# K and Q low parts: all taken by GpSimd, and ahead of its spread copy

## The edit

GpSimd now takes the low part ahead of the spread copy in each step. In the head, the six K and Q units go the same way as the later ones: ScalarE writes high part and `kq`, GpSimd subtracts, behind `rstd(1)`; VectorE's six subtractions there are gone. The counts of `kq_low` start with the head's units.

```diff
@@ gpsimd
             rstd(1)
+            for k, u in enumerate(HEAD_KQ):
+                kq_rest(HEAD_START[u][0], int(HEAD_START[u][1]), 0, k)
             pool.wait_ge(b_loaded, 3 * 16)
...
-                    if not (first and s == 0):
-                        repeat(c * SLOTS + s - 1, (s - 1) % 2)
                     done = unit_in(c, first, last, s - 1)
                     if done and done[0] in "KQ":
                         kq_rest(done[0], done[1], 1 - half, kq_before(c, s - 1))
+                    if not (first and s == 0):
+                        repeat(c * SLOTS + s - 1, (s - 1) % 2)
...
                     if last and s == 3:
-                        pool.wait_ge(kq_low, (CHUNKS - 1) * KQ_FULL + 2)
                         nc.gpsimd.memset(kq[:, 0:P], 1.0).then_inc(ones_made, 1)
@@ scalar, keep
                 nc.scalar.activation(to, bank[:, :], ACT.Identity, bias=bias[:, i:i + 1])
-                act.wait_ge(kq_low, k - KQ0)
+                act.wait_ge(kq_low, k)
                 nc.scalar.activation(kq[:, :], bank[:, :], ACT.Identity, bias=bias[:, i:i + 1]).then_inc(kq_full, 1)
@@ scalar, head
-            for u in HEAD_KQ:
-                kind, i = HEAD_START[u][0], int(HEAD_START[u][1])
-                act.wait_ge(unit_done, u + 1)
-                to, _ = kq_parts(kind, i, 0)
-                bias = bias_q if kind == "Q" else bias_k
-                nc.scalar.activation(to, head_bank[u % 4][:, :], ACT.Identity, bias=bias[:, i:i + 1]).then_inc(kq_full, 1)
+            for k, u in enumerate(HEAD_KQ):
+                name = HEAD_START[u]
+                keep(name[0], int(name[1]), u, 0, k, head_bank[u % 4])
@@ vector, head
-            dve.wait_ge(b_loaded, 3 * 16)
-            for k, u in enumerate(HEAD_KQ):
-                kind, i = HEAD_START[u][0], int(HEAD_START[u][1])
-                if (kind, i) == ("K", 3):
-                    dve.wait_ge(x_loaded, 2 * 16)
-                    for j in range(CB):
-                        block_stats(j, 1)
-                hi, lo = kq_parts(kind, i, 0)
-                bias = bias_q if kind == "Q" else bias_k
-                dve.wait_ge(kq_full, k + 1)
-                nc.vector.scalar_tensor_tensor(out=lo, in0=head_bank[u % 4][:, :], scalar=bias[:, i:i + 1],
-                                               in1=hi.bitcast(F32), op0=ALU.add, op1=ALU.subtract).then_inc(unit_free, 1)
+            dve.wait_ge(x_loaded, 2 * 16)
+            for j in range(CB):
+                block_stats(j, 1)
@@ tensor
             pe.wait_ge(unit_free, len(HEAD_START))
+            pe.wait_ge(kq_low, len(HEAD_KQ))
...
-                pe.wait_ge(kq_low, count(min(kq_before(c, n % SLOTS - 1), KQ0 + (CHUNKS - 1) * KQ_FULL + 2) - KQ0))
+                pe.wait_ge(kq_low, min(kq_before(c, n % SLOTS - 1), KQ0 + (CHUNKS - 1) * KQ_FULL + 2))
```

## What the kernel has to compute

```python
def attn(x):                       # x already through layernorm
    q, k, v = (x @ wq.T + bq), (x @ wk.T + bk), (x @ wv.T + bv)      # split into 16 heads
    scores = jnp.einsum('bhqd,bhkd->bhqk', q, k) * dh ** -0.5 + bias  # -inf where |i - j| > 128
    return jnp.einsum('bhqk,bhkd->bhqd', softmax(scores), v) @ wo.T + bo
x = x + attn(_layernorm(x))
x = x + ffn(_layernorm(x))         # q_input @ q_weight.T * w_scale * i_scale + bias
```

## Where the time went without the edit

| what | value |
|---|---|
| time, median of 3 runs | 1642.88 us (1642.25 to 1644.2) |
| profiled execution, its own time | 1642.25 us |
| its span | 1640.0 us |
| TensorE busy | 1594.1 us (97%) |
| VectorE busy | 1245.8 us (76%) |
| ScalarE busy | 1150.6 us (70%) |
| GpSimd busy | 444.4 us (27%) |
| TensorE's share of the chain that ended last | 95% |
| TensorE busy in the stretch 60 to 1500 us | 1431.38 of 1440 us, granted clock 1.00 |
| ScalarE's full copy to kq (L589), median of one | 0.68 us |
| GpSimd's low part of K or Q (L512), median of one, x122 | 1.30 us |
| GpSimd's spread copy (L537), median of one, x256 | 0.29 us |

### Profiler output for the unedited kernel

One profiled execution on the slowest core, in us unless ns is written; L12 is line 12 of the kernel. 1 busy time (PEld: TensorE's weight loads), 2 busy tenths in 40 slices (PEclk: granted clock), 3 DMA queues, 4 the chain that ended last, 5 costly groups with the idle time before them and its releaser, 6 DMA issues.

```text
span 1640.0 us, 45192 instructions
## 1 busy us (share of the span) xinstructions
PE 1594.1 (97%) x16440; PEld 1254.4 (76%) x16451; DVE 1245.8 (76%) x3728; ACT 1150.6 (70%) x3067; POOL 444.4 (27%) x597
## 2 busy tenths in 40 slices
PE   7999999999999999999999999999999999998698
PEld 6778888787778788787778888787778888776354
DVE  7777777777777777877787777777777787668687
ACT  3676776767777676767777677777777676766487
POOL 3132232223333232323323222322323232321100
PEclk9999999999999999999999999999999999999799
DMA  5100101010100101010010101011010101000498
GB/s 173 35 20 27 53 15 53 28 53 15 53 28 28 47 21 53 28 41 27 28 52 27 41 28 53 15 42 38 27 53 15 53 28 45 23 27 27 143 388 317
DMA packets 47960, 92.82 MB, mean 57 GB/s; under 512 B 3840, under 2 KB 3840, under 8 KB 47744
## 3 DMA queue, kind: packets, MB, share of 16 engines
q1 hardware_dynamic: 47744, 89.93, 16.0%
HBM read 56.37 MB, written 33.55 MB: 55 GB/s over the span
## 4 chain that ended last, share of the span: by engine, by line
PE 95%; DVE 2%; ACT 1%; issue 1%; DMA 0%; POOL 0%; DVEq 0%; SPq 0%; POOLq 0%; ACTq 0%
PE bank L1111 21%; PE bank L1009 15%; PE bank L1011 15%; PE bank L1010 14%; PE bank L1096 11%; PE bank L1130 10%; PE bank L1216 4%; PE bank L1030 2%; PE bank L1115 2%; PE bank L1206 1%; PE bank L1213 1%; DVE probs_t L832 0%; ACT kq L589 0%; ACT queries_hi L587 0%; DVE probs L846 0%
## 5 line engine op out<-in xcount | busy, mean ns | idle before, releaser
L632 ACT ACTIVATE probs<-probs,neg_max 128x384 f32<-128x384 f32 (+1 forms) x1024 | 609.8, 599 | 14.3 <-DVE neg_max L846 13.0
L846 DVE CUSTOM_DVE_ANT_0 probs<-bank,mask 128x384 f32<-128x384 f32 (+1 forms) x1024 | 509.5, 535 | 51.6 <-PE bank L1096 41.7
L1111 PE MATMUL bank<-ident,probs 128*128 128x128 f32 x2944 | 422.5, 278 | 12.3 <-DVE probs_t L832 7.5
L1111 PEld LDWEIGHTS bank<-ident,probs 128*128 128x128 f32 x2944 | 331.3, 141 | 105.3 <-issue 53.8
L625 ACT COPY probs_t<-bank 128x384 f32<-128x384 f32 (+1 forms) x512 | 238.3, 465 | 209.1 <-PE bank L1111 195.9
L832 DVE COPY probs_t<-bank 128x384 f32<-128x384 f32 (+2 forms) x512 | 312.0, 609 | 73.0 <-PE bank L1115 72.0
L537 POOL COPY spread<-inv_sum 128x128 f32<-128x128 f32 x256 | 74.5, 291 | 944.0 <-DVE inv_sum L836 627.4
L632 ACT ACTIVATION_READ_ACCUMULATOR probs<-probs,neg_max 128x1 f32 x1024 | 194.7, 190 | 0.0
L1130 PE MATMUL bank<-probs_t,v 128*32 128x128 f32 x5888 | 176.6, 276 | 0.8 <-ACT probs_t L625 0.8
L1130 PEld LDWEIGHTS bank<-probs_t,v 128*32 128x32 f32 x5888 | 158.6, 111 | 24.1 <-issue 22.3
L639 ACT CAST att_hi<-att 128x512 fp32r<-128x512 f32 x64 | 39.6, 619 | 184.6 <-DVE att L854 184.6
(11 more groups left out here) (124 smaller groups left out, 2865.8 us busy)
## 6 DMA issues: line engine op xcount, KB each, us to landing
x_res<-in_L_attn_x_dram SPq DMA_DIRECT2D x64, 256.0 KB, 2.7
out_dram<-x_res SPq DMA_DIRECT2D x64, 256.0 KB, 2.0
out_dram<-v SPq DMA_DIRECT2D x32, 512.0 KB, 7.1
x_in<-in_L_attn_x_dram SPq DMA_DIRECT2D x15, 1024.0 KB, 5.4
probs<-out_dram SPq DMA_DIRECT2D x12, 512.0 KB, 6.4
probs_t<-out_dram SPq DMA_DIRECT2D x12, 512.0 KB, 6.5
x_in<-out_dram SPq DMA_DIRECT2D x8, 512.0 KB, 6.4
x_in<-in_L_attn_x_dram SPq DMA_DIRECT2D x4, 256.0 KB, 3.7
```

Of the source, the lines that this page charges most:

```text
L632: nc.scalar.activation(probs[:, j, cols], probs[:, j, cols], ACT.Exp, bias=neg_max[:, j:j + 1], scale=-1.0, accum_out=row_sum[:, j:j + 1]) ...
L846: nc.vector.tensor_tensor_reduce(out=probs[:, j, cols], in0=scores[h][:, cols], in1=mask[:, cols], scale=-SCALE, scalar=FAR, op0=ALU.add, ...
L1111: last = nc.tensor.transpose(t_bank[h % 2][:, j * P:(j + 1) * P], probs[:, parity * HG + h, j * P:(j + 1) * P], ident[:, :])
```

## Forecast, written ahead of the run

TensorE was taken to bound the stretch holding nearly all the time. Step 12 (16.5 us), two key blocks (1 us) and the head (3.5 us) summed to 21 us more: 1663.5 us, range 1656 to 1669 us.

## Measured

Slower: a run takes 1.4% more time than it did.

| | kernel before | changed kernel |
|---|---|---|
| time, median | 1642.7 us (1642.25 to 1644.2) | 1665.34 us (1663.17 to 1666.79) |
| ratio | | 1.0135 (95% interval 1.0117 to 1.0152) |
| span of the profiled execution | 1640.0 us | 1662.2 us |

The change makes the kernel 22.6 us slower. The first fence is from the page of the changed kernel: busy time of each engine, and the chain that ended last, by engine (the kernel before: TensorE 95%).

A forecast was written before the change was run, and what follows sets the result against it.

The forecast's parts named there:

- Main cause: Step 12 of 14 chunks: rstd, then the subtraction on GpSimd, delay the spread copy, so TensorE turns it late; 1.2 us each.
- Loss adds up: Between 60 and 1500 us TensorE is busy 1431.38 of 1440 us, so whatever holds it up is lost.
- The way to the other side: Step 12's late turn made up from small gaps, output projection fed sooner: about 1642 us; faster 0.02, within 0.2% 0.04.
- the term for two key blocks: Slots with two key blocks, whose turns come sooner, may add 1 us.
- The head: Before the first scores: subtractions wait behind rstd, then alternate with ScalarE's copies on one buffer; 4.3 us late, 3.5 net.
- the step 12 term: Late turns of the spread copy in the 14 chunks with such an rstd: 16.5 us in all.
- The 0.8 us that the prediction expected back: Head: four VectorE normalisations before the first minimum are done by then, returning about 0.8 of 4.3 us.

## Afterwards

### Why the prediction was right, and where its terms were off

The prediction was 21 us more, 1663.5 us; measured were 1665.34 against 1642.7 us. (21 us on top of the 1642.88 us of the page before would have been 1663.9.)

**Main cause, right.** The change makes the kernel 22.6 us slower mostly because in step 12 of 14 chunks GpSimd now does three things in a row before the copy of the inverse sums that TensorE waits for: rstd (0.23 + 1.04 us), the low part of K (1.28 us), then the copy (0.29 us). The copy ends at 213.11 us in the changed kernel, TensorE turns it at 213.17, 1.71 us behind the start of its last turns of the probabilities, where the kernel before needed 0.69: it would have been ready 1.0 us earlier. The spread turns fall back by 14.14 us in these 14 steps. With the order of the step changed and the head left alone, the kernel took 1656.32 us, 13.8 us more than before. With everything changed but the copy first again in step 12, it took 1647.65 us, and the 14 losses were gone (-0.07 us together). With the new order kept in every step and rstd moved behind the copy in step 12, it took 1648.89 us and they were gone as well (-0.03 us). So neither the new order nor rstd holds TensorE by itself, only the two together: rstd starts when VectorE's statistics are out (at 210.28 us, after GpSimd waited 5.22 us for them), and what stands behind it on GpSimd can start only after that.

**Its size, somewhat too large.** The prediction took 1.2 us for each step 12, 16.5 us in all; it is 1.01 us each, 14.1 us. It had let the turn follow the end of the copy by about 0.2 us, and the copy start 1.27 us behind the low part. The timeline shows the turn only 0.06 us behind the copy's end, and the copy starting 1.22 us behind the low part. Another 0.06 us per chunk, 0.86 us together, shows in the turn of the step that follows; the prediction had no term for it, and why it arises stays open.

**Loss adds up, right.** The prediction held that what delays TensorE there is lost, as it was busy 1431.38 of 1440 us. The 14 losses stay in the difference to the end of chunk 14: all other steps together do not make them up but add 0.70 us.

**The way to the other side, rightly held unlikely; the term for two key blocks, not borne out.** It was said that small gaps at the ends of steps might make up for the late turn. They do not at step 12. They do in a step with two key blocks, for which the prediction added 1 us: the only such turn that comes late, in step 2 of the first chunk, is 0.48 us late, and step 3 has made that up. So this term came to nothing.

**The head, right in its mechanism, too small in size: 3.5 us predicted, 6.2 us measured.** From the fourth turn of x to the first scores it takes 28.78 us against 24.02 before, so 4.76 us more where 4.3 were predicted: six low parts stand behind an rstd and then take turns with ScalarE's copies on one buffer, at 2.1 us each as forecast, but one of them took 1.56 us, and the last took 0.2 us more to reach TensorE. With rstd moved between the fourth and the fifth low part this distance was 25.36 us and the kernel took 1660.32 us instead of 1665.34. The other 1.44 us lie between the first scores and the first spread turn.

**What the prediction left out: the clock.** TensorE waits 6.38 us there, and from 45.3 us, still within the wait, to 52.1 us the granted clock is 0.50, which is 1.2 of 2.4 GHz. Here is that stretch (us, busy times, granted clock before the DMA share):

```profile
45.30:52.10 6.80, 4.36 (x20) 3.49 (x21) 1.73 (x9) 2.76 (x9) 1.43 (x2) 0.50 0.00 1
```

From the first scores to the first spread turn it takes 8.86 us. With 20 spare matmuls put into the wait the granted clock stayed 1.00 and the same work took 6.93 us: the half clock costs 1.93 us. The Trainium skill, "TensorE: Matmul & The Clock Gate", Part 1, holds the throttled state for the default and says that activity releases it; the runs with and without the spare matmuls agree. By the penalty in the Terms section of that page, half of the throttled time, an estimate of 3.4 us would follow for the whole 6.8 us. But TensorE still waited through the first 2.4 us of them and was busy for 4.36, and for these the estimate is 2.2 us, near the 1.93 measured. The 0.8 us that the prediction expected back from normalisations done early is 7.42 - 6.93 = 0.49 us: the kernel before took 7.42 us over this distance, the one with the spare matmuls 6.93.

That the sum came so near is in part luck, as its errors cancelled: the step 12 term was 2.4 us too large, the head 2.7 us too small. The 1 us for two key blocks came to nothing, and 0.9 us in the steps 13 and 2.0 us at the end of the span stood in no term. The head of 6.2 us appears in the two profiled executions as 5.36 us, since the fourth turn of x itself came 0.84 us earlier in the one of the changed kernel, and that turn moves from run to run in all kernels.

**Open.** From the last spread turn of chunk 14 to the end, TensorE has the same work in every kernel, and still the profiled executions differ there. The kernel before took 193.05 us at a mean granted clock of 0.93, the changed kernel 195.05 us at 0.92, which is 2.0 of the 22.2 us between the spans. With the head's rstd moved it was 194.89 us at 0.92. With the copy first again in step 12, and with rstd behind both, it was 193.40 and 193.51 us at 0.93. With the order alone changed, and with the spare matmuls, it was 191.56 and 191.47 us at 0.95. The time goes with the clock in all seven, and the stretches of half clock lie at different places (from 1489.1 us for 6.8 us in the changed kernel, from 1487.0 for 3.4 us with the order alone). Executions of one kernel differ in the same way: with the order alone, 1655.66 us at a mean clock of 0.994 over the span, 1659.79 us at 0.991. That the clock is the cause there was not tried; but differences of 2 or 3 us between medians should not be put down to a single term.

### What to carry to other kernels

GpSimd, 27% busy, could stop TensorE, 97% busy. Before moving an operation ahead of another in its queue, look up for every kind of step what else stands in that row and when the consumer needs the later result: here the steps had the slack but for one in each of 14 chunks, and that one was the larger part of the price (14.1 us; the head was 6.2). A new wait of the matmul engine is to be priced with the clock behind it, and errors of single terms are only seen when the loss is followed through the span, term by term, from fixed points that the change doesn't touch.

### What was unexpected of the hardware

- A wait of 2.95 us of TensorE was followed by 3.4 us at a granted clock of 0.50. With a wait of 6.38 us there were 6.8 us of it, the last 2.4 us of the wait and the 4.4 us behind it. The wait of 1.91 us behind the spare matmuls and that of 1.61 us in the kernel before were followed by none: the granted clock of their stretches 43 to 50 us is 1.00.
- GpSimd's subtraction of 128x512 takes 1.30 us; VectorE's, with the bias in it and reading the bank, took 0.75 us. The Trainium skill, "GPSIMD Engine Reference", section 4.1, gives about twice the time of VectorE for operations with two inputs; here it is 1.7 times.
- GpSimd and VectorE seem to slow each other. A low part on GpSimd usually takes 1.30 us, but the second one of the head took 1.55 to 1.56 us in four kernels, where the four normalisations of VectorE run beside it (35.74 to 39.52 us in the changed kernel). With rstd moved between the low parts it took 1.30 us, and those normalisations came later. VectorE is slower there too: the four normalisations take 3.78 us in the changed kernel, and 1.91 us in the kernel before, where GpSimd stood idle beside them. In the step 12 with rstd behind both, a normalisation took 1.23 us beside GpSimd's addition of the residual's bias (212.33 to 213.62 us), where the median is 0.54. That the two engines hinder each other was not tried by itself.
